# A pair's score tiles seven half steps apart, the second batch's first tile made before the stream, and another spread of sums

**Profiler page.** The page is one execution under the profiler, slowest core; times in us unless marked ns, Lnnn a source line. Parts: engine busy times, 40 slices in busy tenths (PEclk is TensorE's granted clock), DMA queues, the critical chain, the costliest instruction groups (busy, mean ns, idle before and its releaser), DMA issues.

```text
span 2027.2 us, 25518 instructions
## 1 busy us (share of the span) xinstructions
PE 1904.3 (94%) x8196; PEld 1541.0 (76%) x8196; DVE 1631.9 (81%) x2939; ACT 959.2 (47%) x1376; POOL 1554.2 (77%) x1316
## 2 busy tenths in 40 slices
PE   0958989999999999999999999999999999999997
PEld 0427867787888788787888878887888888888886
DVE  7796899988988899988988899988988677743333
ACT  0314544445555554555545554554546454444442
POOL 0105867788888888888888788888888788888886
PEclk9979989999999999999999999999999999999999
DMA  9847979999999999999999999999998889989996
GB/s 351 305 168 214 320 230 271 257 285 286 297 299 289 286 285 310 283 277 288 298 302 283 293 282 296 302 278 295 292 255 211 218 221 235 231 212 240 231 230 176
DMA packets 150083, 541.45 MB, mean 267 GB/s; under 512 B 17088, under 2 KB 17600, under 8 KB 149952
## 3 DMA queue, kind: packets, MB, share of 16 engines
q1 hardware_dynamic: 113088, 405.59, 57.0%
q0 software_dynamic: 36864, 134.23, 35.1%
HBM read 405.54 MB, written 134.22 MB: 266 GB/s over the span
## 4 chain that ended last, share of the span: by engine, by line
PE 78%; DVE 18%; DMA 2%; issue 1%; POOL 0%; ACT 0%; POOLq 0%; SPq 0%; DVEq 0%; ACTq 0%
PE ps_y L374 20%; PE ps_y L375 20%; PE ps_y L376 20%; PE ps_out L400 5%; PE ps_out L398 5%; PE ps_out L399 5%; DVE low L659 4%; DVE rest L668 4%; DVE xs L606 2%; DVE y_lo L718 2%; DVE o_sb L725 2%; DMA stage<-x_time_dram 2%; PE ps_adj L346 1%; PE ps_adj L347 1%; PE ps_adj L348 1%
## 5 line engine op out<-in xcount | busy, mean ns | idle before, releaser
L568 POOL TENSOR_TENSOR o_sb<-o_sb,x_nat 128x512 f32<-128x512 f32 x512 | 662.8, 1327 | 291.9 <-DVE o_sb L725 165.9
L374 PE MATMUL ps_y<-adj_hi,xt_hi 128*128 128x512 f32 x2048 | 802.7, 392 | 21.6 <-DVE adj_lo L679 21.6
L375 PE MATMUL ps_y<-adj_lo,xt_hi 128*128 128x512 f32 x2048 | 799.1, 390 | 0.0
L376 PE MATMUL ps_y<-adj_hi,xt_lo 128*128 128x512 f32 x2048 | 798.9, 390 | 0.0
L558 POOL TENSOR_TENSOR xt_lo<-xt_in,xt_hi 128x512 fp32r<-128x512 f32 x512 | 666.0, 1333 | 80.7 <-ACT xt_hi L511 80.7
L725 DVE TENSOR_TENSOR o_sb<-ps_out,emb_sb 128x512 f32<-128x512 f32 x512 | 331.1, 688 | 338.8 <-PE ps_out L400 338.4
L524 ACT CAST y_hi<-ps_y 128x512 fp32r<-128x512 f32 x512 | 297.0, 589 | 573.0 <-PE ps_y L376 572.9
L374 PEld LDWEIGHTS ps_y<-adj_hi,xt_hi 128*128 128x128 f32 x2048 | 386.2, 189 | 104.2 <-DVE adj_lo L679 22.5
L375 PEld LDWEIGHTS ps_y<-adj_lo,xt_hi 128*128 128x128 f32 x2048 | 386.1, 189 | 81.3 <-issue 1.4
L376 PEld LDWEIGHTS ps_y<-adj_hi,xt_lo 128*128 128x128 f32 x2048 | 385.7, 188 | 80.7
L718 DVE TENSOR_TENSOR y_lo<-ps_y,y_hi 128x512 fp32r<-128x512 f32 x512 | 327.7, 682 | 7.5 <-ACT y_hi L524 7.3
(11 more groups left out here) (109 smaller groups left out, 1023.1 us busy)
## 6 DMA issues: line engine op xcount, KB each, us to landing
xt_in<-xt_dram SPq DMA_DIRECT2D x256, 512.0 KB, 4.7
x_nat<-x_dram POOLq DMA_DIRECT2D x256, 512.0 KB, 8.4
out_dram<-o_sb SPq DMA_DIRECT2D x256, 512.0 KB, 5.2
stage<-x_time_dram SPq DMA_DIRECT2D x224, 512.0 KB, 8.3
stage<-x_dram SPq DMA_DIRECT2D x32, 512.0 KB, 4.5
cw_sb<-cw_dram SPq DMA_DIRECT2D x1, 1024.0 KB, 7.7
cwa_sb<-cwa_dram SPq DMA_DIRECT2D x1, 1024.0 KB, 9.9
memT_sb<-mem_t_dram SPq DMA_DIRECT2D x1, 256.0 KB, 5.5
```

Source lines behind the costliest of these rows:

```text
L374: nc.tensor.matmul(o, xt_hi[:, g % XS, s, i, :], hi, start=i == 0, stop=False)
L375: nc.tensor.matmul(o, xt_hi[:, g % XS, s, i, :], lo, start=False, stop=False)
L376: last = nc.tensor.matmul(o, xt_lo[:, g % XS, s, i, :], hi, start=False, stop=i == NT - 1)
L568: nc.gpsimd.tensor_tensor(o_sb[:, g % OB, s, :], o_sb[:, g % OB, s, :], x_nat[:, g % XN, s, :], ALU.add).then_inc(row_done, 1)
```

**Starting point.**

| | before |
|---|---|
| median of 3 runs | 2031.94 us |
| profiled execution, its time | 2029.0 us |
| profiled execution, its span | 2027.2 us |
| TensorE matmuls, busy | 1904.3 us (94%) |
| VectorE, busy | 1631.9 us (81%) |
| GpSimd, busy | 1554.2 us (77%) |
| ScalarE, busy | 959.2 us (47%) |

**Reference program.**

```python
xw = einsum('bcnt,dc->bdnt', x, W_w) + W_b          # B, C, N, T = 8, 128, 512, 64
h = sum over t of xw                                # (b, n, c)
e = h @ a_vec[:c] + transpose(h @ a_vec[c:])        # (b, n, n)
adj1 = softmax(relu(h @ memory.T * scale)); adj2 = softmax(relu(h @ h.T * scale))
adj_w = softmax(e * cw + (stack(adj1, adj2) @ fc_w[0] + fc_b[0]) * cwa)
adj = adj_w where it is among the top 409 of its row, else 0
xh = einsum('bcnt,bnm->bcmt', xw, adj); xh = theta, then conv_w over the channels
return (xh + conv_b) * emb + x
```

**Patch.** The starts of a pair's two tiles lie seven half steps apart instead of six. The second batch's first tile has its score matmuls and its relu before the stream, in `ps_out`, so the first channel mix waits for that tile's attention. The searches and makings of that batch start earlier, and the sums over time start later in the first batches of the stream and end two half steps earlier.

```diff
-MAKE = [49, 55, 10, 16]
+MAKE = [48, 55, 9, 16]
...
-MAKE_1 = [4, 10, 22, 28]
-SEARCH_1 = [22, 22, 40, 40]
-SPREAD_1 = [16, 16, 19, 19]
-MASK_1 = [38, 39, 60, 61]
-PROJECT_H, PROJECT_WH = 45, 47
+MAKE_1 = [-2, 4, 11, 18]
+SEARCH_1 = [10, 16, 37, 39]
+SPREAD_1 = [27, 23, 21, 19]
+MASK_1 = [38, 40, 60, 61]
+PROJECT_H, PROJECT_WH = 44, 46
...
+SUM_FROM = {r: (r - 3) * UNITS + {3: 56, 4: 51, 5: 48}.get(r, PROJECT_H + 2) for r in range(3, B)}
...
 def sum_at(r, j):
-    return 11 * j // 8 if r == 2 else (r - 3) * UNITS + PROJECT_H + 1 + 2 * j
+    if r == 2:
+        return j if j < 12 else 12 + 3 * (j - 12) // 2
+    until = (r - 2) * UNITS + PROJECT_H - 2
+    return SUM_FROM[r] + (until - SUM_FROM[r]) * j // (CHUNKS - 1)
...
         def score_banks(a, i):
+            if a == 1 and i == 0:
+                return ps_out
             return ps_y[0] if a == 0 and i % 2 == 1 else ps_adj
...
                 if a > 0:
-                    pe.wait_ge(attn_ready, a * NT + i)
-                if a > 0 and i == (0 if a == 1 else 2):
+                    pe.wait_ge(attn_ready, NT if a == 1 and i == 1 else a * NT + i)
+                if a > 0 and i == (1 if a == 1 else 2):
                     pe.wait_ge(bias_ready, a)
...
             def channel_mix(g):
                 for s in range(2):
                     pe.wait_ge(yl_ready, 2 * g + s + 1)
+                    if g == 0:
+                        pe.wait_ge(attn_ready, NT + 1)
...
                 if i >= WB:
                     act.wait_ge(logit_sum, a * NT + i - WB + 1)
+                elif a > 0:
+                    act.wait_ge(logit_sum, a * NT)
```

**Estimate beforehand.** The prediction took TensorE as the bound from 420 us on and VectorE in the first batch. Gains of 10, 14 and 5 us made 29 us; less 5 for new collisions, it forecast 2008 us, range 1996 to 2026.

**After the run.** Faster: a run takes 1.6% less time than it did.

The kernel after takes 1999.95 us (median of 6 runs, 1996.31 to 2001.95) against 2030.91 us of the kernel before (6 runs, 2028.43 to 2037.2): ratio 0.9844, 95% interval 0.9827 to 0.9862, so 31 us or 1.6% faster. The profiled executions have spans of 2027.2 and 1997.4 us, 29.8 us apart.

A forecast was written before the change was run, and what follows sets the result against it.

The forecast's parts named there:

- The term for the first batch: First batch, about 157 to 410 us: 14 of TensorE's 19.1 us of waits gained, plus 5 us for the clock.
- clock part: First batch: 5 us added for the granted clock, which drops to 0.85 and 0.95 after TensorE's waits.
- VectorE's idle time being filled: First batch's first 70 us: early score matmuls, searches from 10 and 16 and early sums fill VectorE's 24 idle us.
- The later batches: From 420 us on: tiles seven half steps apart gain 10 of TensorE's 11.2 us of waits for attentions.
- the deduction: 5 us taken off for new collisions: denser transfers from 193 to 228 us, and a nearly full VectorE delaying its in-order work.
- The way to a slower kernel: First third of the first batch: early chunks land late, VectorE stands before them, 2042 us results; chance of slower 0.08.

The follow-up runs named there:

- run 152: Not a label of a run: TensorE had run 152 matmuls from 193 to 228 us in the kernel before, against 156 in the kernel after.

**Why the prediction was right, and where its sizes were off.**

**The main cause.** The kernel is 31 us faster chiefly because VectorE no longer falls behind in the stream's first batch. VectorE makes one bias row per batch; from the first bias row to the second, this batch took 258.2 us before and 238.8 us after, 19.4 of the 29.8 us by which the profiled spans differ. TensorE's waits for VectorE there fell from 19.1 to 4.8 us. That VectorE's load is what made the batch long is shown by a kernel that changed nothing but that load: with the second batch's searches cut from 13 to 7 rounds, and every tile and sum at its old place, the first batch took 241.3 us. The change itself takes almost no work out: VectorE was busy for 227.4 us of this batch before and 225.8 us after. What it changes is the order of that work.

**The term for the first batch was right, its clock part about twice too large.** The prediction expected VectorE to be loaded about 94% throughout this batch, and it was at 94.6%. It counted 14 us from waits (19.1 us down to 5) and 5 us from the clock. The waits gave 14.3 us. The mean granted clock would give 6.7 us more (10.2 us short of full speed from 158 to 403 us before, 3.5 us after), but a low clock costs nothing while TensorE waits or before the batch begins. In the kernel before, around its longest wait (length of the stretch, busy us of TensorE's matmuls with their number, weight loads, VectorE, ScalarE and GpSimd, then granted clock, transfers' share, GB/s):

```profile
263.50:269.50 6.00, 0.00 (x0) 0.00 (x0) 5.97 (x13) 1.13 (x2) 5.56 (x5) 0.50 0.98 282
269.50:273.50 4.00, 3.97 (x9) 3.14 (x10) 3.60 (x7) 1.01 (x2) 1.48 (x2) 0.50 1.03 323
```

TensorE ran no matmul in the first of these rows, so only the second cost time. In all, matmuls of the first batch ran at the lower level, 1.2 of 2.4 GHz, for some 10.9 us before and 5.4 us after; at half speed that is 5.4 and 2.7 us lost, so about 2.7 us given back. The early tile's six score matmuls, 1.4 us at 0.23 us each, also left the batch, for time in which TensorE waited anyway. The three make 18.4 of the 19.4 us; the last 1 us was not traced.

**It is not one lever.** The prediction spoke mostly of VectorE's idle time being filled. Putting the searches alone back cost the first batch 7.8 us, putting its tiles alone back to six half steps apart (a half step is one time step of the stream, some 3.5 us) 6.8 us, putting the sums alone back 3.9 us. I had expected the first to bring back more than half of the loss and the second nearly nothing; neither came true. Late searches delay the scaled outputs (10.8 us of waits instead of 4.8), close tiles bring back waits of a tile's score matmuls for the attention of the tile before, the weighted sum of its two softmaxes that VectorE makes (5.6 us in 2). A reading that fits all of them, though no run shows it by itself: VectorE is nearly full throughout this batch, and each of the three gives room at another place; a distance of six half steps between tiles costs little where VectorE keeps up (waits of at most 1.4 us in the later batches before) and up to 8.9 us where it doesn't. What starting the first tile before the stream is worth by itself was not tried.

**The later batches were sized a little high.** With the tiles seven half steps apart, the prediction took 10 of the 11.2 us that TensorE waited for attentions there. The six batches after the first gained 7.8 us, and 7.7 us with the spacing as the only change. Over all the kernels, the five with seven half steps there took 1369.5 to 1376.4 us for these batches and the three with six took 1379.7 to 1387.9 us, so the mechanism is right. The wait for the attention fell to 2.4 us, but new waits of 2.7 us came up. One batch, the sixth, lost 2.8 us (230.1 to 232.9): TensorE waited 2.4 us in it for an attention that came late behind a single slow instruction of VectorE, shown below, and 1.3 us for a scaled output.

**The term that was off is the deduction.** The prediction took 5 us off for new collisions, late chunks of input on full queues among them, and came to 24 us of gain where 29.8 (spans) and 31.0 (medians) were measured. The transfers did get denser, 337 GB/s at a share of 1.04 from 193 to 228 us, but VectorE's waits from 158 to 420 us have no line for a chunk that had not landed, and in that stretch TensorE ran 156 matmuls where it had run 152. The way to a slower kernel that was named, VectorE standing in front of late chunks, did not happen. The collisions that did happen were already in the later batches' shortfall of 2.2 us.

**The opening.** The first bias came 2.5 us earlier, and nothing had been forecast there. Over the eight kernels it came at 163.3 to 166.0 us; kernels with the new tiles and searches of the first batch and kernels without them lie in that same range, so I don't count these 2.5 us as the change's. They are part of why the spans differ by more than was forecast.

**Whether the parts add up is open.** The prediction added the first batch's part and the later batches' part as if they were independent. With the first batch's tables and the new sums, but the later tiles six half steps apart, the six later batches took 1387.9 us in the trace, 8.2 us more than in the kernel before, and the wait for the attention grew from 11.2 to 14.6 us. By the traces the two parts alone gave 8.1 and 11.7 us of span, together 29.8 us. By the medians, against the kernel before run beside them, they gave 17.0 and 15.1 us, which is the 31 us of the whole change within a few us. There the kernel before itself ran from 2028.15 to 2046.09 us. So a dependence between the parts is seen in one trace of each kernel, and the times do not show it.

**What to carry to other kernels.**

Look at the engine that feeds the bound one stretch by stretch, not over the span: VectorE was 81% busy overall and yet 34.85 of 35 us busy where TensorE waited (298 to 333 us), after two stretches of 35 us earlier in the same batch with 15 and 9 idle us. Move deferrable work into that idle time, and where an engine must stay full, place the pieces that another engine waits for one slot further ahead. When parts of a schedule are tried one by one, compare times with runs of the old kernel made beside them before saying whether they add up: here two parts gave 8.1 and 11.7 us by their traces, 17.0 and 15.1 us by their medians, and about 30 us together. A mean granted clock counts waiting time too; what it costs is the matmul time spent at the lower level.

**What the runs showed of the hardware that was not expected.**

VectorE's busy time rose from 1631.9 to 1653.8 us with the same 2939 instructions. Three groups of instructions account for 20.5 of the 21.9 us, all with two tensor inputs in SBUF: the mask (41.2 to 50.2 us in all), the first term of the logits (33.1 to 39.2 us) and the low part of h (7.9 to 13.3 us). The first term's instructions take 0.75 us in the median, but one, in the sixth batch, takes 5.59 us. VectorE in the kernel after, by time (start, us), and under it GpSimd in the same moment:

```profile
1352.16 1.28 DVE L730 TENSOR_TENSOR y_lo<-ps_y,y_hi 128x512 fp32r<-128x512 f32 x2
1353.36 5.59 DVE L644 SCALAR_TENSOR_TENSOR prob<-e_row,wh,cw_sb 128x512 f32<-128x512 f32 x1
1358.87 1.21 DVE L618 TENSOR_REDUCE xs<-stage 128x16 f32<-128x1024 f32 x1
```

```profile
1353.06 2.83 POOL L580 TENSOR_TENSOR o_sb<-o_sb,x_nat 128x512 f32<-128x512 f32 x2
1355.57 2.82 POOL L570 TENSOR_TENSOR xt_lo<-xt_in,xt_hi 128x512 fp32r<-128x512 f32 x2
1358.05 1.18 POOL L574 DMA_DIRECT2D x_nat<-x_dram  x1
```

GpSimd had started 0.30 us earlier on four instructions in a row, and VectorE's ended 0.56 us after the last of them (1358.39 us). The splits of y just ahead of it, with one input in PSUM, take their usual 1.28 us for two. The attention of that tile then came late, and TensorE's only wait for one in the later batches, 2.4 us, is in this batch. The same instruction of the sixth batch in two other kernels, with the searches put back and, under it, with the first batch's tiles six half steps apart:

```profile
1367.26 5.15 DVE L644 SCALAR_TENSOR_TENSOR prob<-e_row,wh,cw_sb 128x512 f32<-128x512 f32 x1
1369.49 1.54 DVE L644 SCALAR_TENSOR_TENSOR prob<-e_row,wh,cw_sb 128x512 f32<-128x512 f32 x1
```

In the first, GpSimd again ran four instructions, from 1366.57 to 1371.85 us, VectorE's ended 0.56 us after the last of them, TensorE waited 2.2 us for that tile's attention and the batch took 232.7 us. In the second there was no such wait, and the batch took 228.5 us. In the Trainium skill, the page "SBUF — State Buffer" (sections "Who interferes with whom" and "Summary: rules for kernel authors") says that a VectorE instruction with two SBUF inputs contends with a GpSimd instruction that reads SBUF, and that the second to issue is blocked fully until the first finishes. The traces agree as far as the times go: the long instruction started second both times, and it ended only after four of GpSimd's, one after another. No run changed GpSimd's work to test it.

The second surprise is what a short wait costs. TensorE in the kernel after, before and after its longest wait of the first batch:

```profile
312.95 0.77 PE L408 MATMUL ps_out<-y_hi,p_split 128*128 128x512 f32 x1 [3.52 <-DVE o_sb L737]
...
317.35 0.63 PE L383 MATMUL ps_y<-adj_lo,xt_hi 128*128 128x512 f32 x1
...
317.78 0.63 PE L384 MATMUL ps_y<-adj_hi,xt_lo 128*128 128x512 f32 x1
...
318.50 0.40 PE L383 MATMUL ps_y<-adj_lo,xt_hi 128*128 128x512 f32 x1
...
318.74 0.40 PE L384 MATMUL ps_y<-adj_hi,xt_lo 128*128 128x512 f32 x1
```

After 3.52 idle us the matmuls start 0.43 us apart for some 5 us, then 0.24 us apart: the granted clock was 0.50, its lower level of 1.2 GHz, from 313 to 318 us, and came back to 2.4 GHz. Twelve matmuls at 0.43 instead of 0.23 us lose some 2.5 us, so the wait of 3.52 us cost about 6 us. The mean of 0.90 from 298 to 333 us would make it 3.5 us, but it also counts the end of the wait, when the clock was already low and TensorE had nothing to run.
